# The first half of a linear attention normalised and projected before the second half's statistics, with its bias accumulated in PSUM

## The diff under test

The first half is normalised, transposed and projected as soon as its own root is there; VectorE takes the statistics of the second half after that, and ScalarE applies the second normalisation instead of VectorE. The transposes of the second half move between the fourth and fifth key-value product. The output bias `bo` is added to x by GpSimd, and the part of the bias that depends on `bq` is put into the PSUM banks of the result by TensorE, with one product over 512 columns per half onto which the four tile products accumulate. The rounding of the second half of `w_in` moves from the first attention into the feed-forward, ahead of the clearing of the padding. The products on dummy data at the start go from five to three.

```diff
--- before.py
+++ after.py
@@ -264,7 +264,6 @@
         vk = s.sb("vk", [P, P])
         vk_wo = s.sb("vk_wo", [P, D])
         fold = s.sb("fold", [P, D])
-        bias = s.sb("bias", [P, D])
         warm = s.sb("warm", [P, CHUNK])
         rooted = s.sb("rooted", [P, 1])
         p_t = [s.psum(f"p_t{u}", [P, CHUNK]) for u in range(2)]
@@ -292,6 +291,7 @@
         y_ready = s.sem("y_ready")
         x_done = s.sem("x_done")
         later_in = s.sem("later_in")
+        inverted = s.sem("inverted")
         next_inverted = s.sem("next_inverted")
 
         zeroed = s.sem("zeroed")
@@ -307,7 +307,7 @@
 
 
 
-        WARM_FIRST, WARM_LAST = 5, 4
+        WARM_FIRST, WARM_LAST = 3, 4
 
         @block.sync
         def _(sp):
@@ -325,12 +325,18 @@
             sp.wait_ge(first_here, 16)
             sp.dma_start(c.x_rows[0:1, :], c.ident[0:1, 0:D]).then_inc(later_in, 16)
             sp.wait_ge(routing_here, 16)
+            sp.wait_ge(w_here[W_CHUNKS - 1], 16)
             sp.wait_ge(later_in, 16 * 4)
 
         @block.gpsimd
         def _(pool):
             nc.gpsimd.memset(c.minus_half[:], -0.5).then_inc(zeroed, 1)
             padded.zero(zeroed)
+            pool.wait_ge(fold_here, 16)
+            for u, (lo, hi) in enumerate(HALVES):
+                pool.wait_ge(xn_ready, hi)
+                nc.gpsimd.tensor_tensor(c.x[:, lo:hi, :], c.x[:, lo:hi, :], bo.unsqueeze(1).broadcast_to([P, CT, D]),
+                                        ALU.add).then_inc(biased, 1)
             pool.wait_ge(routing_here, 16)
             for tiles, codes in c.token_codes.items():
                 for t in range(tiles):
@@ -344,17 +350,18 @@
             nc.scalar.activation(rooted[:], warm[:, 0:1], ACT.Sqrt)
             for u, (lo, hi) in enumerate(HALVES):
                 norm.root(act, range(lo, hi), u + 1)
-            for u, (lo, hi) in enumerate(HALVES):
+                if u:
+                    act.wait_ge(inverted, 1)
+                    for t in range(lo, hi):
+                        norm.apply_by_scalar(xn[:, t, :], t).then_inc(xn_ready, 1)
                 act.wait_ge(xt_ready, u + 1)
                 nc.scalar.activation(xnt[:, lo * P:hi * P], p_t[u][:], ACT.Copy).then_inc(xnt_ready, 1)
             act.wait_ge(vkwo_ready, 1)
             nc.scalar.activation(vk_wo[:], p_fold[:, 1], ACT.Copy).then_inc(vkwo_copied, 1)
             act.wait_ge(fold_ready, 1)
             nc.scalar.activation(fold[:], p_fold[:, 2], ACT.Copy).then_inc(fold_copied, 1)
-            for n in range(W_CHUNKS):
-                at = w_chunk(n)
-                act.wait_ge(w_here[n], 16)
-                nc.scalar.activation(c.w_high[:, at], c.w_in[:, at], ACT.Copy).then_inc(w_high, 1)
+            act.wait_ge(w_here[0], 16)
+            nc.scalar.activation(c.w_high[:, w_chunk(0)], c.w_in[:, w_chunk(0)], ACT.Copy).then_inc(w_high, 1)
 
             next_norm.root(act, range(0, CT), 1)
             act.wait_ge(next_inverted, 1)
@@ -366,17 +373,18 @@
         def _(dve):
             own = Steps(dve, own_step)
             nc.vector.memset(warm[:], 1.0).then_inc(warmed, 1)
-            for u, (lo, hi) in enumerate(HALVES):
-                dve.wait_ge(x_in[u], 16)
-                norm.statistics(own, range(lo, hi))
-            for u, (lo, hi) in enumerate(HALVES):
-                norm.invert(dve, own, range(lo, hi), u + 1)
-                for t in range(lo, hi):
-                    last = norm.apply(xn[:, t, :], t)
-                last.then_inc(xn_ready, 1)
+            dve.wait_ge(x_in[0], 16)
+            norm.statistics(own, range(0, CT))
+            norm.invert(dve, own, range(0, CT), 1)
+            for t in range(CT):
+                norm.apply(xn[:, t, :], t).then_inc(xn_ready, 1)
+            dve.wait_ge(x_in[1], 16)
+            norm.statistics(own, range(CT, TILES))
 
             dve.wait_ge(first_here, 16)
             for n in range(TILES):
+                if n == 1:
+                    norm.invert_for_scalar(dve, own, range(CT, TILES), 2, inverted)
                 dve.wait_ge(kv_ready, n + 1)
                 if n >= 4:
 
@@ -386,15 +394,9 @@
             dve.wait_ge(vk_ready, TILES)
             nc.vector.tensor_tensor(vk[:], p_fold[:, 0], mask, ALU.mult).then_inc(vk_masked, 1)
 
-            dve.wait_ge(fold_copied, 1)
-            nc.vector.tensor_tensor(bias[:], p_fold[:, 3], bo, ALU.add).then_inc(biased, 1)
-            dve.wait_ge(biased, 1)
             for u, (lo, hi) in enumerate(HALVES):
-                own.did(nc.vector.tensor_tensor(c.x[:, lo:hi, :], c.x[:, lo:hi, :],
-                                                bias[:].unsqueeze(1).broadcast_to([P, CT, D]), ALU.add))
-            for u, (lo, hi) in enumerate(HALVES):
+                dve.wait_ge(biased, u + 1)
                 dve.wait_ge(y_ready, u + 1)
-                own.wait(own.n)
                 nc.vector.tensor_tensor(c.x[:, lo:hi, :], c.x[:, lo:hi, :], p_y[u][:], ALU.add).then_inc(x_done, 1)
                 if u:
                     next_norm.invert_for_scalar(dve, own, range(0, CT), 1, next_inverted)
@@ -412,19 +414,25 @@
             pe.wait_ge(warmed, 1)
             keep_warm(nc, p_y[0][:].rearrange("p t d -> p (t d)"), warm[:], WARM_FIRST)
             pe.wait_ge(first_here, 16)
-            for u, (lo, hi) in enumerate(HALVES):
-                pe.wait_ge(xn_ready, u + 1)
+            def transposes(u):
+                lo, hi = HALVES[u]
                 for t in range(lo, hi):
+                    pe.wait_ge(xn_ready, t + 1)
                     last = nc.tensor.transpose(p_t[u][:, (t - lo) * P:(t - lo + 1) * P], xn[:, t, :], c.ident)
                 last.then_inc(xt_ready, 1)
+
+            transposes(0)
             for n in range(TILES):
+                if n == CT:
+                    transposes(1)
+                    vk_of(n - 1)
                 pe.wait_ge(xnt_ready, n // CT + 1)
                 if n >= 2:
 
                     pe.wait_ge(kv_copied, n - 1)
                 nc.tensor.matmul(p_kv[n % 2][:, 0:2 * D], xnt[:, n * P:(n + 1) * P], wkv,
                                  start=True, stop=True).then_inc(kv_ready, 1)
-                if n >= 1:
+                if n >= 1 and n != CT:
                     vk_of(n - 1)
             vk_of(TILES - 1)
 
@@ -432,12 +440,15 @@
             pe.wait_ge(vk_masked, 1)
             nc.tensor.matmul(p_fold[:, 1], vk[:], wo, start=True, stop=True).then_inc(vkwo_ready, 1)
             pe.wait_ge(vkwo_copied, 1)
-            nc.tensor.matmul(p_fold[:, 2], wq, vk_wo[:], start=True, stop=True)
-            nc.tensor.matmul(p_fold[:, 3], bq, vk_wo[:], start=True, stop=True).then_inc(fold_ready, 1)
-            pe.wait_ge(fold_copied, 1)
+            nc.tensor.matmul(p_fold[:, 2], wq, vk_wo[:], start=True, stop=True).then_inc(fold_ready, 1)
             for u, (lo, hi) in enumerate(HALVES):
+                nc.tensor.matmul(p_y[u][:], bq, vk_wo[:].unsqueeze(1).broadcast_to([P, CT, D]), start=True, stop=False,
+                                 skip_group_check=True)
+                if u == 0:
+                    pe.wait_ge(fold_copied, 1)
                 for t in range(lo, hi):
-                    last = nc.tensor.matmul(p_y[u][:, t - lo, :], xnt[:, t * P:(t + 1) * P], fold[:], start=True, stop=True)
+                    last = nc.tensor.matmul(p_y[u][:, t - lo, :], xnt[:, t * P:(t + 1) * P], fold[:], start=False, stop=True,
+                                            skip_group_check=True)
                 last.then_inc(y_ready, 1)
             keep_warm(nc, p_t[0][:], xnt[:, 0:CHUNK], WARM_LAST)
 
@@ -543,7 +554,7 @@
         y_ready = sem("y_ready")
         x_high = sem("x_high")
         if first:
-            pads_zeroed = sem("pads_zeroed")
+            rounded_then_zeroed = sem("rounded_then_zeroed")
             w_low = sem("w_low")
         x_low = sem("x_low")
         weights_ready = sem("weights_ready")
@@ -556,8 +567,10 @@
         sum_copied = [sem(f"sum_copied{u}") for u in range(2)]
         back_ready = sem("back_ready")
         x_added = sem("x_added")
-        next_shifted = sem("next_shifted")
-        stored = sem("stored")
+        if next_norm is not None:
+            next_shifted = sem("next_shifted")
+        if out is not None:
+            stored = sem("stored")
 
         def turns(j):
 
@@ -613,7 +626,8 @@
 
             nc.scalar.activation(silu_warm[:], c.ident[:, 0:1], ACT.Silu)
             if first:
-                padded.zero_by_scalar(pads_zeroed)
+                nc.scalar.activation(c.w_high[:, E // 2:], c.w_in[:, E // 2:], ACT.Copy).then_inc(rounded_then_zeroed, 1)
+                padded.zero_by_scalar(rounded_then_zeroed)
 
             for j in STEPS:
                 if 0 <= j < S:
@@ -653,6 +667,8 @@
                 own.wait(own.did(ins))
 
             def split_weights(n):
+                if W_PARTS[n] >= E // 2:
+                    dve.wait_ge(rounded_then_zeroed, 1)
                 for e in range(*W_PARTS[n:n + 2]):
```

## What the kernel has to compute

```python
x = x + attn_a(layernorm(x), w_qkv, b_qkv, w_o, b_o)     # linear attention, 8 heads, no softmax
x = x + ffn(layernorm(x), Wg, W1, W2, W3)                # 8 experts, top 2 of each token
x = x + attn_b(layernorm(x), Wq, bq, Wk, bk, Wv, bv, Wo, bo)   # softmax attention, 16 heads
x = x + ffn(layernorm(x), Wg, W1, W2, W3)

def attn_a(x, w_qkv, b_qkv, w_o, b_o):    # x: (4, 1024, 128)
    qkv = (x @ w_qkv.T + b_qkv).reshape(b, n, 3, dh, h)
    q, k, v = transpose(qkv, (2, 0, 4, 1, 3))
    attn = einsum('bhik,bhjk->bhij', q, k)
    out = einsum('bhik,bhkj->bhij', attn, v)
    return out.transpose(0, 2, 1, 3).reshape(b, n, d) @ w_o.T + b_o

def ffn(x, Wg, W1, W2, W3):               # hidden width 352
    top, at = top_k(x @ Wg.T, 2)
    gate = silu(einsum('td,ehd->teh', x, W1)); up = einsum('td,ehd->teh', x, W2)
    y = einsum('teh,edh->ted', gate * up, W3)
    return sum over the two chosen experts of top * y
```

## The kernel as it stood

| | us |
|---|---|
| median of 3 runs | 332.94 (332.31 to 333.28) |
| profiled execution: time | 333.07 |
| its span (slowest core; cores 326.6 to 331.3) | 331.3 |
| PE / DVE / ACT / POOL busy in the span | 298.3 / 232.9 / 162.8 / 55.7 |
| root of the first half, ScalarE: start, duration | 5.43, 0.21 |
| statistics of the second half end | 9.15 |
| copies of two neighbouring key-value tiles start | 18.11, 18.89 |
| VectorE bias sum and additions to x | 0.29 + 1.29 |
| last SyncE issue of the first stage: start, duration | 6.26, 0.49 |
| root of the next norm's first half, ScalarE: start | 27.69 |
| first work of the feed-forward starts | 30.34 |

### Its profile

The page is one execution under the profiler, slowest core; times in us unless marked ns, Lnnn a source line. Parts: engine busy times, 40 slices in busy tenths (PEclk is TensorE's granted clock), DMA queues, the critical chain, the costliest instruction groups (busy, mean ns, idle before and its releaser), DMA issues. The chain is left out here.

```text
span 331.3 us, 5807 instructions; the slowest of 8 cores (326.6 to 331.3 us)
## 1 busy us (share of the span) xinstructions
PE 298.3 (90%) x1956; PEld 224.3 (68%) x1956; DVE 232.9 (70%) x603; ACT 162.8 (49%) x337; POOL 55.7 (17%) x73
## 2 busy tenths in 40 slices
PE   7687997999999994877999999999999976899994
PEld 3463584999999982544667666666666543799993
DVE  3558966887778766398988787898960355488782
ACT  2137951333333324488657767676678430234331
POOL 0400026222333000108001103000000003433200
PEclk9799555899999999699999999999999969599998
DMA  7981002010104000003000200200000000311500
GB/s 187 316 303 43 24 8 48 11 25 26 23 18 24 10 2 0 0 1 66 1 0 2 63 2 2 48 19 2 0 2 0 3 32 16 40 19 26 24 2 32
DMA packets 4125, 12.15 MB, mean 37 GB/s; under 512 B 1057, under 2 KB 1698, under 8 KB 3842
## 3 DMA queue, kind: packets, MB, share of 16 engines
q1 hardware_dynamic: 2882, 9.30, 9.6%
q0 software_dynamic: 1216, 2.49, 6.0%
HBM read 9.16 MB, written 1.05 MB: 31 GB/s over the span
## 5 line engine op out<-in xcount | busy, mean ns | idle before, releaser
L1168 DVE TENSOR_REDUCE s_row_max<-s_bank 128x1 f32<-128x512 f32 x128 | 80.6, 683 | 14.0 <-PE s_bank L1297 13.9
L1107 ACT ACTIVATE s_prob<-s_bank 128x512 f32<-128x512 f32 x128 | 69.0, 607 | 30.4 <-PE s_bank L1325 29.7
L1325 PE MATMUL s_bank<-s_q_st,k_pad 128*128 128x256 f32 x256 | 55.2, 305 | 0.8 <-ACT s_whole L1094 0.6
L1325 PEld LDWEIGHTS s_bank<-s_q_st,k_pad 128*128 128x128 f32 x256 | 42.9, 189 | 18.1 <-ACT s_prob L1107 8.9
L1297 PE MATMUL s_bank<-k_pad,s_q_st 128*128 128x512 f32 x128 | 52.4, 422 | 1.9 <-DVE s_row_max L1168 1.5
L593 POOL DMA_INDIRECT f_x_slot<-x_rows,f_x_index x38 | 36.7, 965 | 100.8 <-ACT f_y_parts L633 53.9
L743 DVE COPY f_turned<-f_bank 128x512 f32<-128x512 f32 (+2 forms) x44 | 27.2, 618 | 28.8 <-PE f_bank L832 26.8
L818 PE MATMUL f_bank<-w_high,f_x_parts 128*128 x152 | 40.7, 352 | 1.2 <-issue 0.7
L621 ACT ACTIVATE hid<-f_bank 128x352 f32<-128x352 f32 x38 | 17.6, 464 | 42.2 <-PE f_bank L818 42.0
L851 PE MATMUL f_bank<-f_spread,f_y_parts 128*128 128x512 f32 (+1 forms) x152 | 37.8, 370 | 0.5 <-DVE f_y_parts L757 0.5
L1338 PE MATMUL s_bank<-s_prob,v_all 128*32 128x256 f32 x512 | 34.3, 385 | 0.4 <-ACT s_prob L1107 0.4
(11 more groups left out here) (158 smaller groups left out, 375.3 us busy)
## 6 DMA issues: line engine op xcount, KB each, us to landing
w_in<-in_w_in SPq DMA_DIRECT2D x2, 1408.0 KB, 13.5
w_out<-in_w_out SPq DMA_DIRECT2D x2, 768.0 KB
k_pad<-s_k_st SPq DMA_DIRECT2D x12, 128.0 KB, 2.4
pack_b<-in_pack_b SPq DMA_DIRECT2D x1, 777.0 KB
f_x_slot<-x_rows,f_x_index POOLq DMA_INDIRECT x38, 2.9
x<-in_x SPq DMA_DIRECT2D x2, 256.0 KB, 4.6
x_rows<-xn SPq DMA_DIRECT2D x2, 256.0 KB, 3.2
pack_first<-in_pack_first SPq DMA_DIRECT2D x1, 320.0 KB, 4.2
```

Source lines behind the costliest of these rows:

```text
L1107: nc.scalar.activation(prob[n % (2 * GH)][:].rearrange("p a q -> p (a q)"), e_bank(n)[:], ACT.Exp, scale=SCALE).then_inc(exp_done, 1)
L1168: nc.vector.reduce_max(row_max[u % 2][:, t, h, half:half + 1], p_s[n % RING][:], AX_X).then_inc(max_done, 1)
L1325: last = nc.tensor.matmul(e_bank(n)[:, a * UQ:(a + 1) * UQ], k_pad[g % 2][h][:, first:first + P], q_st[g][:, at:at + UQ], start=True, stop ...
```

## A guess before measuring

The first attention, a serial chain across all engines, would become bounded by weight loads ending at about 25.4 us; the next stage starting near 25.7 instead of 30.34 gains 4.6 us, giving 328.4 us, range 326.4 to 330.8.

## Measured

The kernel now needs 3.8% more time.

The changed kernel takes 345.73 us (344.77 to 346.15), against 332.94 before: ratio 1.0382, 95 % interval 1.0353 to 1.0411. It is slower by 12.8 us. The profiled execution took 346.04 us, its slowest core spans 344.2 us.

The account below looks back on a forecast made before the run.

Parts of the forecast that it names:

- the clock as a side risk: TensorE loses its high clock in attention or regains it later in the expert loop: 333.5 us or more; slower 0.03.
- the shorter idle stretch before the transposes: First attention: TensorE's idle stretch before the transposes shrinks, so two warm-up products fewer should not matter.
- Early normalisation: First attention: first half normalised by 7.1 us; next stage starts near 25.7 rather than 30.34, 4.6 us gained.
- The chain behind it: First attention: key-value copy waits for second-half statistics (9.15); last product ends at about 16.2 instead of 20.62, 4.4 us gone.
- TensorE's two bias products: First attention's tail: they put back under 0.9 us, while VectorE's bias additions leave the chain.
- Rounding moved: Feed-forward: ScalarE takes on 2.5 us of rounding, hidden because it idled 6.96 us before its first loop instruction.
- The loads as a floor: First attention: weights bound the stage, SyncE's wait ends at about 25.4 us, so no more than 4.7 us can be had.
- the roots (25.52, forecast 25.3): First attention: with the tail summed to 9.2 us instead of 9.45, compute would end near 25.3.

## Looking back

### Why the prediction was wrong

**The main cause of the outcome.** The changed kernel is slower because TensorE's granted clock falls from 1.00 to 0.81 near the end of the first attention, in 16 of 20 core pairs (15 of 20 when measured again). In the profiled execution all eight cores fell, at 22 to 23 us, and stayed below 1.00 until 182 to 184 us. The fallen cores took 342.1 us in the mean, the others of the same kernel 326.6. The price lies where TensorE bounds the kernel: in the expert loop 346 products per 60 us instead of 403, 10.1 us, and 5.4 us more up to the second feed-forward. Two things together made the fall frequent: the early normalisation and what TensorE does at the end of the attention. Without the first, and all else as changed, 0 of 40 pairs fell; with the first, but the 512-column bias products undone and the closing dummy products on ones, 0 of 20. With only one of the two softened, 10 of 32 (ones) and 2 of 16 (bias, four executions) fell. In the kernel with both softened some cores also reached the closing products later and at half clock, so whether their load or their timing did it isn't separated.

The Trainium skill's page "TensorE: Matmul & The Clock Gate", section "Seeing it yourself", names a peak-current limiter that takes TensorE to 13/16 of its clock once three cores of a die run dense matmuls, and says that operands of zeros or ones don't trip it. The traces agree in the level (0.81), and the run with the closing products on ones in the direction (10 of 32 pairs against 31 of 40 in the two measurements of the changed kernel, not side by side). They differ in two places, and there the measurement decides: the page has the whole die fall, while here single pairs of a die fell; and it wants 1.95 GHz budgeted for dense work of all cores, while the kernel before held 1.00 in all eight cores from 60 to 100 us of the expert loop.

**The step that failed: the clock as a side risk.** The prediction did name a loss of TensorE's clock as its rival, but as more time at half clock, with 333.5 us or more, and gave being slower a chance of 0.03. It looked for the loss in idle stretches and took the shorter idle stretch before the transposes as a reason for safety. What the runs showed in its place is another level, 0.81, which no stretch of the trace of before had shown as its steady clock. It came in the attention's dense closing products, out of full clock and with no idle stretch right before it, and a fallen core took 15.5 us more in the mean (342.1 against 326.6). The kernel before has such executions too, as its later runs showed: 4 of 216 pairs, and one execution of 345.56 us among five. The change turned a rare event into the rule.

**Early normalisation: right, but over-sized.** The prediction shortened the first stage by 4.6 us, from 30.34 to 25.7. In the same slowest-core view it came to 3.7 us (26.66), and in the mean of the eight cores to 2.4 us (28.68 to 26.32). The baseline was the slowest core of before. It had a granted clock of 0.57 from 12 to 16 us, which had stretched its chain: beside core 3, which kept its clock, it was 0.46 us behind at the first transposes (10.67 against 10.21) and 1.75 us behind at the mask product (20.62 against 18.87). The other seven, three of them with half-clock spells of their own, started the feed-forward between 27.8 and 29.1 us. So a time saved in that core is partly its half-clock spell. Where no pair fell, the program gained about what this step gives: the cores of the changed kernel that kept their clock took 326.7 us in the mean, against 328.6 for the kernel before on the same chip; executions without a fallen pair took 330.3 to 331.0 us, against 332.9, when either the bias part was undone or the closing products read ones, and 330.9 against 334.2 when both were. The forecast for the kernel was 328.4.

**The chain behind it.** The first key-value copy was put at 9.15 us (measured 8.93) and the mask product at 16.2 (17.04). These are the slowest core's; in the mean of the eight the mask product started at 16.7. Part of the 0.8 us is VectorE's: the small operation that makes the shift took 0.88 us (9.50 to 10.38) instead of 0.16, while GpSimd's addition of the bias ran from 9.09 to 10.35, and ScalarE's normalisation waits for it. In each of the five cores in which the two overlapped by more than 0.1 us, VectorE's operation ended 0.01 to 0.03 us after GpSimd's; in the other three it took 0.16. The Trainium skill's page "GPSIMD Engine Reference", section "1. Specifications", has the two engines share their SBUF interfaces, with contention for VectorE instructions that have two SBUF inputs, as this one has; the trace agrees. With the bias part undone, and so without that addition, the same operation took 0.16 us in seven of the eight cores and 0.26 in one. Another 0.4 us lie in the last four key-value tiles, 3.96 us from their copy to the mask product instead of 3.6. That TensorE's two bias products put back under 0.9 us was right: from the mask product to the closing products it took 5.09 us against 4.23.

**Rounding moved: right.** ScalarE's 2.54 us in the feed-forward are hidden; from the feed-forward's start to the first gather it took 16.47 us in the mean against 16.74. The root that rounding had held back until 27.69 follows its variance at once (22.89).

**The loads as a floor: the time right, the bound wrong.** SyncE's wait still ends at about 25.4 us:

```profile
SPq L329 <- DMA x_rows<-pack_first: 17.8, 1, 17.8
```

What ended the stage was neither this nor the roots (25.52, forecast 25.3) but the closing dummy products at 26.40, which the prediction had left out of its sum. With both new parts but the old normalisation they also ended last, at 30.12, in a kernel that took the time of the one before (ratio 0.9997). Shortening the tail of VectorE and ScalarE was worth nothing while four dummy products stood behind the two new bias products: with the bias part undone the feed-forward started at 26.2 us in the mean of the cores, with it at 26.3.

**What stays open.** Why the early normalisation is needed. It isn't the idle stretch that it removed: with TensorE made to wait there, all eight cores fell to half clock at 10 to 12 us and still 12 of 24 pairs fell to 0.81 later. It isn't only the weight loads beside the dense products: moved away, 4 of 48 pairs fell, but with loads added beside the old order only 1 of 44, and with the pause the fall came when their traffic was over. One reading fits many of the traces, not all: the change lines the cores up. Their bias products start within 1.2 us of each other, counted in each core's own span (17.7 to 18.9), against 4.0 us with the old normalisation (19.7 to 23.7). A second execution of the changed kernel with all cores fallen shows 0.9 us, and executions without a fall 1.7 us (loads moved away) and 2.7 us (closing products on ones); in the run with the pause the four fallen cores lay within 0.8 us (21.7 to 22.5) and the four that kept their clock within 2.8 (21.1 to 23.9). Against it stands the run without opening products, where four cores within 1.1 us of each other kept their clock. How the cores' spans lie to each other isn't in the traces, and staggering them wasn't tried, so this is argued and not shown. The counts come from different chips too. Of the variants only the one with the pause ran beside the changed kernel; the three with one part undone or softened share another chip, the two that moved or added loads and the one without opening products a third, and the one with both parts softened ran on a fourth.

### What to carry to other kernels

Where all eight cores run the same TensorE-bound program, read the granted clock of every core in every execution, not the slowest core's trace alone: a change in the order of TensorE's work can cost a level of clock for 160 us, and here 2.4 us gained became 12.8 us lost. Products on dummy data are a part of that load; reading ones instead of real data went with fewer falls here (10 of 32 pairs against 31 of 40), though 5 of 8 executions still had one. See whether they end the stage before tuning what runs beside them. Size a gain from the mean of the cores if the slowest one had a half-clock spell in just that stretch.

### What the runs showed of the hardware

- Pairs of neighbouring cores fell together, not dies: within one execution cores 0 and 1 took 327.4 and 326.8 us at 0.92 and 0.93, cores 2 and 3 of the same die 339.5 and 340.0 at 0.86.
- The fall outlasts its trigger. It began in the closing dummy products and lasted some 160 us; between about 31 and 55 us the same cores also went down to 0.50 and came back to 0.81, not to 1.00.
- An earlier spell at half clock was no protection: cores that had been at 0.50 from 10 to 14 us fell to 0.81 at about 26 us all the same.
- In one execution four cores ran at 0.79 to 0.80 and took 355.6 to 358.5 us, so a further loss beyond the usual 342 exists.
- The clock row of a trace can read 1.00 at the start while TensorE runs at about half pace: without the opening products it read 1.00 from 6 to 12 us, and the first four 128x256 instructions took 2.07 us, where the changed kernel's took 1.13. The length of the instructions shows it.
- A VectorE operation with two inputs in SBUF ended only with the GpSimd addition of 128x512 that ran beside it: in five cores it ended 0.01 to 0.03 us after that addition and took up to 0.88 us instead of 0.16.
